# A recommendation tower on one core: all gathered rows kept on chip, rounds reordered, projection in 64-row tiles

### What does this kernel compute?

```python
x = layer_norm(r_dense_t @ Wd.T, gd, bd)                       # 512 x 128
y = layer_norm(einsum('bnd,ed->bne', e, Ws), gs, bs)           # 26 rows to 128 each, row by row normed
y = layer_norm(einsum('bne,pn->bep', y, Wsi), gsi, bsi)        # 26 fields mixed into 32, normed over the 32
T = concatenate([x[:, None], swapaxes(y, 1, 2)], 1)            # 33 x 128 a sample
Z = einsum('bnd,bmd->bnm', T, T)[:, TRIL_I, TRIL_J]            # 528 products
z = (layer_norm(Z @ Wl.T, gl, bl) * mask)                      # 512, the first 384 kept
h = relu(concatenate([z, r_dense_t], 1) @ W_top1 + b_top1)     # 512
h = relu(h @ W_top2 + b_top2)                                  # 256
out = h @ W_top3                                               # 1
```

### Which lines change?

- `e` and the index list hold all four tiles; VectorE adds up all indices at the start; no gather waits for a buffer any more. The loops are unrolled.
- A round now transposes its successor's rows, mixes its own fields, and runs the successor's `e_gram` before its own projection and the gram of the round before.
- `fields` uses both halves as one 128-column weight. `project` no longer pads each half's weights to 128 rows: the two halves are 64-row tiles, issued alternately. The very last round projects in plain float32.
- The row variances come from one VectorE instruction for each pair of 64 columns, with an accumulated output, in place of a product, a reduction and a scaling.
- The gram is copied to a layout with the groups innermost; identity matmuls (`move_main`, `move_x`) move it between partitions, and one ScalarE copy with two small ones places it. `interact` multiplies in plain float32, with no high and low parts of `z_q` and of the weights.
- The last tile's end has an order of its own; the head's banks change.

```diff
+        e = sb("e", [P, TILES * 2 * PAIRS, DIM])
+        z_s = sb("z_s", [P, 2, ITEM, GROUPS])
+        z_q = sb("z_q", [P, 2, KX, 4, GROUPS])
...
             for q in range(ROUNDS):
+                lo, n = slots(q)
+                pool.wait_ge(index_ready, 1 if q < CHUNKS else 2)
                 for t in range(lo, lo + n):
                     pool.indirect_dma_start(e[:, t, :], None, a["table"],
...
             def project(q):
...
+                    r = slice(HALF * h, HALF * h + HALF)
+                    pe.matmul(y_bank(q, h), bias_l[r, :], bias_r[r, :, :].rearrange("p b j -> p (b j)"),
+                              start=True, stop=False, skip_group_check=True)
...
+                for weight, part in ((wgt_h, u_h), (wgt_l, u_h), (wgt_h, u_l)):
+                    if part is u_l:
+                        pe.wait_ge(u_split, q + 1)
+                    for h in range(2):
+                        r = slice(HALF * h, HALF * h + HALF)
+                        last = pe.matmul(y_bank(q, h), weight[r, :], part[r, q % 2, :], start=False,
+                                         stop=part is u_l, skip_group_check=True)
...
+            def move_main(k, bank, span):
...
+                for b in range(4):
+                    for jj in range(4):
+                        last = pe.matmul(moved(bank, rows_of(jj), 0, JX, span)[:, :, b, :, :],
+                                         ident[:, rows_of(b)],
+                                         group_cols(k, slice(2 + JX * jj, 2 + JX * jj + JX), span),
+                                         start=True, stop=True)
...
             def interact(k, js, bank=p_o):
...
+                for j in js:
+                    last = pe.matmul(bank[:, :], z_q[:, k % 2, j, :, :].rearrange("p b g -> p (b g)"), we[:, j, :], start=(j == 0),
+                                     stop=(j == KX - 1))
...
+            for q in range(ROUNDS - 3):
+                k, c = divmod(q, CHUNKS)
+                transposes(q + 1)
+                fields(q)
+                e_gram(q + 1)
+                if k >= 1:
+                    if c == 0:
+                        sample_gram(q - 1)
+                    if c == 1:
+                        interact(k - 1, range(0, 2))
+                    if c == 2:
+                        turn_z(k - 1)
+                project(q)
+                if q >= 1 and (k == 0 or c > 0):
+                    sample_gram(q - 1)
+                if k >= 1:
+                    if c == 0:
+                        move_x(k - 1, p_gr, MOVE_X, ALL_GROUPS)
+                        move_main(k - 1, p_o, ALL_GROUPS)
+                    if c == 1:
+                        interact(k - 1, range(2, KX))
+                    if c == 2:
+                        hidden1(k - 1)
+                    if c == 3:
+                        hidden2(k - 1)
...
             def rows_sum(q):
...
+                for t in range(n):
+                    last = dve.scalar_tensor_tensor(prod[:, t * DIM:(t + 1) * DIM], e[:, at + t, :], 1.0 / EMB,
+                                                    p_eg[:, t * DIM:(t + 1) * DIM], ALU.mult, ALU.mult,
+                                                    accum_out=ss[:, t:t + 1])
...
+                split_u(q)
+                rows_sum(q + 1)
+                if k >= 1 and c == 0:
+                    merge(k - 1)
+                norm_sum(q, 0)
+                rows_scale(q + 1)
+                norm_sum(q, 1)
+                norm_scale(q)
+                if k >= 1 and c == 1:
+                    out_stats(k - 1)
+                    out_scale(k - 1)
+                if k >= 1 and c == 2:
+                    add_dense(k - 1)
```

More of the change, by code:

```diff
@@ L232, in wait, with slots, group_cols, quad_cols @@
         def wait(eng, s, value):
-            if not isinstance(value, int) or value > 0:
+            if value > 0:
                 eng.wait_ge(s, value)
[L237 to L250, removed]
+        def slots(q):
+            k, c = divmod(q, CHUNKS)
+            pairs = chunk_pairs(c)
+            return 2 * (k * PAIRS + pairs[0]), 2 * len(pairs)
+        def group_cols(k, cols, span, rows=slice(0, P)):
+            return z_s[rows, k % 2, cols, :].rearrange(
+                "p j (h g) -> p j h g", h=2)[:, :, :, span[0]:span[1]]
+        def quad_cols(k, rows, js, span):
+            return z_q[rows, k % 2, js, :, :].rearrange(
+                "p j b (h g) -> p j b h g", h=2)[:, :, :, :, span[0]:span[1]]
+        def rows_of(n):
+            return slice(PROJ * n, PROJ * n + PROJ)
+        def move_size(span):
+            return 4 * 2 * (span[1] - span[0])
+        def moved(bank, rows, at, js, span):
+            return bank[rows, at:at + js * move_size(span)].rearrange(
+                "p (j b h g) -> p j b h g", j=js, b=4, h=2)
+        def y_bank(q, h):
+            return (p_tr, p_eg)[h][:, :] if q == ROUNDS - 1 else p_y[:, h, :]
         block = ctx.enter_context(nc.Block())
@@ L282, in _ @@
             pool.memset(items[:, :, :, :, 0:1], 1.0).then_inc(items_one, 1)
-            pool.memset(z_q[:, JX, :], 0.0).then_inc(cleared, 1)
+            pool.memset(z_q[:, :, JX, :, :], 0.0).then_inc(cleared, 1)
             pool.wait_ge(cleared, 4)
[L285 to L307, removed]
+            pool.memset(z_q[ROW_ONE:ROW_ONE + 1, :, JX, :, :], 1.0).then_inc(zx_clear, 1)
+            for q in range(ROUNDS):
+                lo, n = slots(q)
+                pool.wait_ge(index_ready, 1 if q < CHUNKS else 2)
                 for t in range(lo, lo + n):
@@ L311, in gathers, with transposes @@
                         bass.IndirectOffsetOnAxis(ap=index[:, t:t + 1], axis=0),
[L312 to L321, removed]
+                    ).then_inc(first_rows if t < FIRST else gathered[q], 16)
         @block.tensor
         def _(pe):
[L326 to L332, removed]
+            def transposes(q):
+                lo, n = slots(q)
+                if q == 0:
+                    pe.wait_ge(first_rows, 16 * FIRST)
+                pe.wait_ge(gathered[q], 16 * (n - FIRST if q == 0 else n))
+                wait(pe, et_copied, q)
+                for i in range(n // 2):
+                    last = pe.transpose(p_tr[:, i * P:(i + 1) * P],
+                                        e[:, lo + 2 * i:lo + 2 * i + 2, :].rearrange("p h d -> p (h d)"),
@@ L333, in transposes, with move_x @@
                                         ident[:, :])
                 last.then_inc(tr_done, 1)
-            def e_gram(k, c):
-                q = CHUNKS * k + c
-                wait(pe, et_copied, q + 1)
+            def move_x(k, bank, at, span):
+                if span[1] == ALL_GROUPS[1]:
+                    pe.wait_ge(merged, k + (2 if k == LAST else 1))
+                else:
+                    pe.wait_ge(merged, k + 1)
+                if k < LAST:
+                    pe.wait_ge(gr_copied, CHUNKS * k + CHUNKS)
+                for b in range(4):
+                    for col, quadrant in ((0, 0), (1, 2)):
+                        last = pe.matmul(moved(bank, rows_of(quadrant), at, 1, span)[:, :, b, :, :],
+                                         ident[:, rows_of(b)], group_cols(k, slice(col, col + 1), span),
+                                         start=True, stop=True)
+                return last
@@ new lines, in move_main @@
+            def move_main(k, bank, span):
+                if k < LAST:
+                    pe.wait_ge(we_ready, KX)
+                    wait(pe, h2_ready, k)
+                for b in range(4):
+                    for jj in range(4):
+                        last = pe.matmul(moved(bank, rows_of(jj), 0, JX, span)[:, :, b, :, :],
+                                         ident[:, rows_of(b)],
+                                         group_cols(k, slice(2 + JX * jj, 2 + JX * jj + JX), span),
+                                         start=True, stop=True)
+                last.then_inc(mv_done, 1)
@@ L339, in e_gram, with fields @@
+            def e_gram(q):
+                pe.wait_ge(et_copied, q + 1)
                 wait(pe, prod_done, q)
-                for n, s in enumerate(chunk_pairs(c)):
-                    last = pe.matmul(p_eg[:, n * P:(n + 1) * P], e_t[:, c % 2, n * P:(n + 1) * P],
+                for i in range(slots(q)[1] // 2):
+                    last = pe.matmul(p_eg[:, i * P:(i + 1) * P], e_t[:, q % 2, i * P:(i + 1) * P],
                                      gram_w[:, :], start=True, stop=True)
                 last.then_inc(eg_done, 1)
-            def fields(k, c):
-                q = CHUNKS * k + c
-                wait(pe, e_scaled, q + 1)
+            def fields(q):
+                k, c = divmod(q, CHUNKS)
+                pe.wait_ge(e_scaled, q + 1)
@@ L354, in fields @@
                             wait(pe, u_split, q)
[L355 to L362, removed]
+                        last = pe.matmul(
+                            p_u[bk % 2][:, (b0 - bk * CB) * PROJ:(b1_ + 1 - bk * CB) * PROJ],
```

(275 more changed lines are left out.)

582 lines of the change are left out of this document (188 added, 394 removed).

### What does the profiler show before the change?

One profiled execution on the slowest core, in us unless ns is written; L12 is line 12 of the kernel. 1 busy time (PEld: TensorE's weight loads), 2 busy tenths in 40 slices (PEclk: granted clock), 3 DMA queues, 4 the chain that ended last, 5 costly groups with the idle time before them and its releaser, 6 DMA issues.

```text
span 192.4 us, 4899 instructions
## 1 busy us (share of the span) xinstructions
PE 154.0 (80%) x1865; PEld 114.6 (60%) x1865; DVE 132.4 (69%) x316; ACT 98.0 (51%) x268; POOL 109.3 (57%) x131
## 2 busy tenths in 40 slices
PE   1694995999299787699909995999999569885985
PEld 1562653667186455478709874687888437572874
DVE  2896548678568985967861666888868588798410
ACT  3021344544256289543531599554639956578142
POOL 6787877787877777787787778777710000000000
PEclk9999699999969999879996997899999999999999
DMA  6412811811111111111011111111100000000000
GB/s 206 168 18 43 300 28 26 295 27 31 27 31 22 31 27 30 28 20 30 21 32 29 30 21 27 27 21 27 27 14 0 0 3 0 0 3 0 5 0 0
DMA packets 4939, 8.06 MB, mean 42 GB/s; under 512 B 2101, under 2 KB 2613, under 8 KB 4794
## 3 DMA queue, kind: packets, MB, share of 16 engines
q0 software_dynamic: 3328, 3.41, 9.5%
q1 hardware_dynamic: 1298, 3.99, 5.6%
q10 hardware_dynamic: 296, 0.43, 0.6%
HBM read 7.83 MB, written 0.00 MB: 41 GB/s over the span
## 4 chain that ended last, share of the span: by engine, by line
PE 33%; POOL 21%; issue 14%; ACT 12%; DVE 11%; DMA 7%; POOLq 0%; ACTq 0%; DVEq 0%
POOL e L309 20%; ACT z_q L249 5%; DMA e<-in_table,index 5%; PE p_u L356 4%; PE p_o L428 3%; PE p_o L405 3%; DVE ss L753 3%; PE p_o L409 2%; PE p_o L406 2%; PE p_y L378 2%; PE p_gr L391 2%; PE p_y L370 2%; DVE items L763 2%; PE p_y L374 2%; PE p_tr L331 2%
## 5 line engine op out<-in xcount | busy, mean ns | idle before, releaser
L309 POOL DMA_INDIRECT e<-in_table,index x104 | 103.0, 990 | 29.5 <-issue 27.2
L356 PE MATMUL p_u<-wt,e 128*64 128x192 f32 (+4 forms) x256 | 21.7, 316 | 4.7 <-DVE e L746 4.7
L753 DVE TENSOR_REDUCE ss<-sq 128x16 f32<-128x512 f32 x32 | 20.8, 678 | 3.0 <-ACT sq L934 3.0
L934 ACT ACTIVATE sq<-p_y 128x512 f32<-128x512 f32 x32 | 17.8, 587 | 9.1 <-PE p_y L378 8.8
L356 PEld LDWEIGHTS p_u<-wt,e 128*64 128x64 f32 x256 | 16.4, 144 | 8.9 <-DVE e L746 5.2
L763 DVE TENSOR_TENSOR items<-p_y,rs 128x512 f32<-128x512 f32 x32 | 20.6, 686 | 1.4
L331 PE MATMUL p_tr<-setup,e 128*128 128x128 f32 x52 | 9.2, 292 | 15.2 <-DMA e<-in_table,index 15.2
L249 ACT COPY z_q<-z_s 32x128 f32<-32x128 f32 (+2 forms) x48 | 19.0, 395 | 1.9 <-DVE z_s L781 1.3
L914 ACT ACTIVATE sd<-var,eps 128x6 f32<-128x6 f32 (+1 forms) x16 | 4.8, 300 | 29.5 <-DVE var L736 29.4
L341 PE MATMUL p_eg<-gram_w,e_t 128*128 128x128 f32 x104 | 18.0, 319 | 1.5 <-ACT e_t L921 1.5
L921 ACT ACTIVATE e_t<-p_tr 128x384 f32<-128x384 f32 (+1 forms) x16 | 8.3, 518 | 20.0 <-PE p_tr L331 20.0
(11 more groups left out here) (149 smaller groups left out, 275.3 us busy)
## 6 DMA issues: line engine op xcount, KB each, us to landing
e<-in_table,index POOLq DMA_INDIRECT x104, 2.4
wl<-in_wl SPq DMA_DIRECT2D x1, 1280.0 KB, 6.0
w<-in_w SPq DMA_DIRECT2D x1, 768.0 KB, 4.9
dense_wd<-in_dense_wd SPq DMA_DIRECT2D x1, 641.0 KB, 4.9
w_w<-in_w_w SPq DMA_DIRECT2D x1, 513.0 KB, 5.9
w_dense<-in_w_dense SPq DMA_DIRECT2D x1, 512.0 KB, 5.4
wsi_touch<-in_wsi_touch ACTq DMA_DIRECT2D x1, 247.0 KB, 5.1
setup<-in_setup ACTq DMA_DIRECT2D x1, 160.5 KB, 2.7
```

What stands on the lines that cost most here:

```text
L309: pool.indirect_dma_start(e[:, t, :], None, a["table"], bass.IndirectOffsetOnAxis(ap=index[:, t:t + 1], axis=0),).then_inc(gathered[c], 16)
L356: last = pe.matmul(p_u[bk % 2][HALF * h:HALF * h + HALF, (b0 - bk * CB) * PROJ:(b1_ + 1 - bk * CB) * PROJ], e[:, 2 * s + h, :], wt[:, s, b ...
L753: dve.tensor_reduce(ss2[:, h, :], sq[:, h, :].rearrange("p (b j) -> p b j", j=PROJ), AX_X, ALU.add).then_inc(ss2_done, 1)
L934: act.activation(sq[:, h, :], p_y[:, h, :], ACT.Square).then_inc(sq_done, 1)
```

### How fast was the old version?

| what | before |
|---|---|
| time, median of 3 runs | 195.46 us |
| profiled execution, span | 192.4 us |
| TensorE matmul busy | 154.0 us (80%) |
| VectorE busy | 132.4 us (69%) |
| ScalarE busy | 98.0 us (51%) |
| GpSimd busy | 109.3 us (57%) |
| GpSimd busy after 146 us | 0 |

### What happened to the run time?

New time over old: 0.909, so faster.

The changed kernel took 177.47 us (median of four, 176.44 to 177.68) against 195.13 us for the kernel before (median of four, 193.70 to 195.89): a ratio of 0.909, 95% interval 0.903 to 0.915, or 17.7 us less. The profiled execution's span fell from 192.4 to 175.8 us. Busy time fell on all engines: TensorE 154.0 to 144.3 us, VectorE 132.4 to 113.1, ScalarE 98.0 to 78.0, GpSimd 109.3 to 103.3.

What follows compares the result with a forecast made beforehand. The prediction took the kernel's last part as a chain whose start the gathers set. Gains of 3, 6 and 4 us less 1 us lost made 12 us, so 195.5 would become about 183 us, between 175 and 192.

Steps and rivals of the forecast that it cites:

- The gathers set the pace: Start of the final chain: 104 gathers near 1.25 us each, 130 us in all; last rows on chip some 3 us earlier.
- 6 us from the last transposes to the last projection: Last round, behind the gathers: the 19 us from its transposes to its projection become an estimated 13 us, 6 us gained.
- 4 us from the last projection to the last interaction: End of the kernel: 13.1 us, mostly small copies between partitions, become 9 us with TensorE turning whole blocks, 4 us gained.
- 1 us lost in the interaction: Interaction: fifteen passes at 0.23 us become five plain ones, near 4.9 us against 3.6, 1 us lost.
- The rival, 104 narrow row sums making the rounds slower: VectorE's row sums: at 0.35 us each, about 1 us more a round, ending near 200 us; chance of slower 0.10.
- Projection halves side by side, 0.9 us less a round: Projection on TensorE: eight full passes at 0.23 us become four pairs, about 0.9 us less a round.

### Why was the forecast right on the side and short in size?

The forecast was 183 us, 12 us less; measured were 177.5 us, 17.7 less. The main cause is that the products of a tile no longer pass between partitions by small copies on ScalarE and VectorE. In the kernel before, with three in four of these copies left out alone, the time fell from 195.1 to 184.0 us, and TensorE's rounds kept step with the gathers again. In the changed kernel, with the main copies of three tiles put back, it rose from 177.5 to 190.9 us.

The forecast added up 3 + 6 + 4 - 1 us for four stretches; they measured 6.5, 13.0, -1.9 and -0.8. That the total came as near as it did is partly luck: the first two terms were 10.5 us too small, the third 5.9 too large.

- *The gathers set the pace, 1.25 us each, their number stays, and the last rows come 3 us earlier.* Right: 104 of them were busy for 101.0 us after and 103.0 before, and the last one was issued at 135.70 us after and 139.66 before. Of these 4.0 us, 2.3 are the pauses in which GpSimd summed indices, 1.7 single gathers that took longer. The last round's transposes came 6.5 us earlier, since before they also queued behind the lagging rounds: they began 5.3 us after the last gather was issued, and 2.8 us after it in the changed kernel. What the earlier gathers are worth in the kernel's time stays open: with index sums and buffer waits put back on GpSimd two executions took 177.4 and 177.5 us, as without.
- *6 us from the last transposes to the last projection, because the rounds before are still being worked off.* This term was mis-sized: it measured 13.0 us (19.25 to 6.22). The forecast priced TensorE's passes and named the moves without a price of their own. It did not see ScalarE's order: eight copies, 3.46 us, stood ahead of a variance root that a whole round waited for. With three in four of the copies left out, 3.6 of the 13.0 us went, and 3.8 more ahead of the stretch. The other 9.4 no run separates; the new order of the rounds, which leaves one projection in this stretch in place of two, is the likeliest source. The projection in 64-row tiles alone gave 1.4 us in the kernel before.
- *4 us from the last projection to the last interaction, a way taken for mostly small copies.* Failed: the way became 1.9 us longer, 15.05 us. The copies' part, from the last gram on, did shrink, from 6.87 to 4.34 us. But the part ahead of the last gram grew from 6.24 to 10.71 us, and the forecast had no term for it: the third tile's hidden layer stands there on TensorE and took 5.49 us in place of 2.94, because the granted clock had fallen to half in the second of two pauses just before. With filler products put into these pauses the whole way was 12.3 us and the kernel took 174.4 us; so even at full clock the estimate of 9 us was too low. TensorE's clock gate is described in the Trainium skill, "TensorE: Matmul & The Clock Gate", Part 1: activity releases the throttle, and idleness brings it back. This trace agrees: granted clock 1.00, then 0.50 after a stretch with TensorE busy for 1.3 of 4 us. With the main copies put back, though, pauses of 1.39 and 1.25 us at the same place left the clock at 1.00.
- *1 us lost in the interaction.* Right: 3.57 us became 4.39, with five plain float32 passes in place of fifteen.
- *The rival, 104 narrow row sums making the rounds slower.* It didn't happen. One took 216 ns, not 350, and they overlap: six with their accumulator reads were done in 0.95 us, where a wide product and a wide reduction of the same six columns took 0.54 and 0.55. TensorE still waited for rows in round 14.
- *Projection halves side by side, 0.9 us less a round.* Right: the pairs start 0.23 us apart, as single passes did, and a projection took 1.1 us in place of 2.0. The Trainium skill, "TensorEngine Tiling (Array Packing)", Key Properties, says that different tiles can execute in parallel; the trace agrees, with these 0.23 us for two passes.

Not separated by a run: the dropped high and low parts of the gram and its weights, and the new order of the rounds. The parts don't add up either: 11.1 us by leaving copies out of the kernel before and 13.4 by putting copies back into the changed one are each measured with everything else in another state.

### What carries over to other kernels?

A block of small copies costs what it delays: look at what is queued behind it on its engine, and whether a chain of other engines waits for that. Here eight copies of 3.46 us held a whole round. TensorE with an identity weight moved such a block between partitions in about 1 us, and one ScalarE copy of 0.60 us placed it. After a reorder, read the granted clock behind short pauses of TensorE that stand ahead of long products: filling two pauses of 1.4 and 1.25 us gave 2.8 us here.

### What did the runs show of the hardware?

Two 64-row matmuls of the projection ran side by side even where all three passes of one half were issued ahead of the other half's: at 139.86, 140.09 and 140.33 us a pass of each half started. The issue order of the halves made no difference to the projection, about 1.1 us either way.

Much the same pauses met different clocks. With the copies put back, pauses of 1.39 and 1.25 us stood at the same place of the end, and the hidden layer ran in 2.94 us; in the changed kernel it took 5.49 us, and 4.53 with the halves issued in turn. What decides between them, no run here shows.
